# ScalarE copies v out with its bias added by a matmul; GpSimd makes the neighbour products one unit ahead

## The chip, the core and the metric

The kernel runs on one core of a Trainium2 chip. The core has five engines with a queue each: PE (TensorE, matmuls), DVE (VectorE), ACT (ScalarE), POOL (GpSimd) and SP (issues DMAs). They take their own instructions in order and wait for each other by semaphores. The metric is the time of one execution in microseconds of the device. Smaller is better.

## The reference, cut to what matters

An audio tower: a convolutional embedding, a state-space layer, a gated expert layer per sequence, a linear attention with decay, and a switch layer with 16 experts and a capacity. 32 sequences of 235 tokens with 128 features pass through it. The change touches the attention:

```python
q = jax.nn.relu(jnp.einsum('bsd,ed->bse', x_seq, Wq) + bq)
k = jax.nn.relu(jnp.einsum('bsd,ed->bse', x_seq, Wk) + bk)
v = jnp.einsum('bsd,ed->bse', x_seq, Wv) + bv
a = jax.nn.sigmoid(jnp.einsum('bsd,ed->bse', x_seq, Wa) + ba)
...
    s = a_t[:, :, None] * s + k_t[:, :, None] * v_t[:, None, :]
    z = a_t * z + k_t
    num = jnp.einsum('bi,bij->bj', q_t, s)
    den = jnp.sum(q_t * z, axis=-1, keepdims=True) + EPS
    return ((s, z), num / den)
```

## The kernel before

The work is cut into 16 units of two sequences, each padded to 256 tokens (two tiles of 128). There are three stages. Stage one (`first`, to about 200 us) does the embedding and the state-space layer. Stage two (`second`, about 200 to 475 us) does the first expert layer, the attention and the routing. The last stage multiplies each expert's rows and scatters them to the output.

In stage two an iteration `u` works on five units at once, each in another phase: `u` (expert layer and layer norm), `w = u-1` (projections to a, q, k, v), `v_ = u-2` (attention weights by levels), `y = u-3` (attention output and routing), `z = u-4` (slots and stores). So one iteration per unit is what sets the pace, and each engine runs its part of it in the order in which the code is written. There is no scheduler.

The decay between two tokens is built by doubling. At level `n` with block size 1, 2, 4, ... 64, DVE multiplies the right half of each block pair of q (`grow_q`, L1195) and the left half of k (`grow_k`, L1201) by the product of the decays of the neighbouring block, `prod[size]`. PE then multiplies small squares of k and q (`near_level` L609 for sizes below 32, `far_level` L618 for 32 and 64, and the cross matmul L725 for 128), and DVE takes the near squares in with `merge` (L1212). `products(n, size)` (L1187) makes `prod[2*size]` from pairs of `prod[size]`; there are six of them in a unit, of 256, 128, 64, 32, 16 and 8 columns, spread between other DVE work.

What the prediction's steps touch, in the order of an iteration:

- ACT: sigmoid of a (L845), then a table load and the output rows of `z` (L853), the transposed expert output (L864, L865, which signals `h2_ready`), q (L868), k (L874), the normalised rows of `u` (L881, which waits for DVE's `shift`, L1322), the copies of the near and far squares (L891, L897) and of the cross square (L902) into `attn`, and last the copy of the transposed rows u3 (L907). The next iteration begins with the other table load (L843).
- PE: the attention output AV (L661 to L664), the projection to a (L651), level 2, the expert layer (L599, L600), level 4, q, level 8, k, level 16, v (L689), levels 32 and 64, the ranks (L703 to L708), the first near squares of unit `w` (L609), the cross matmul (L725), and the transposes of u3 (L732), after which the next AV follows.
- DVE: ends its part with q times a (L1354), the last `grow_q` and `grow_k`, and the copy of v with its bias out of PSUM (L1367), of 128 rows by 644 columns.
- POOL: `h2c` (L420, waits for v), the scaled weights of the next unit (L407, L409), the slots of `z` (L429 to L446), and four indirect DMAs (L452).

The bias of v (`bvx`) has a part that is worked out from the gate's matmuls in stage one and read out by DVE at L1080, just ahead of `gT` (L1082), for which PE waits before L562.

## Time and profile before

| | |
|---|---|
| median of 3 runs | 587.65 us (586.44 to 588.78) |
| the profiled execution | 589.72 us, span 587.9 us |
| busy, of the span | PE 73%, DVE 69%, ACT 46%, POOL 42% |
| mean granted TensorE clock | 0.890 |

The profile comes from one execution, which took 2.07 us more than the median. A duration in it is that of one instruction. Instructions of one engine overlap a little at their ends, so the step from one start to the next is often shorter than the duration. A number in square brackets is idle time of the engine just before the instruction, with what ended it.

### The profile page before, as it was taken

How to read it: one execution, taken by the hardware profiler on the slowest of the kernel's cores; microseconds unless marked ns; L12 is line 12 of the kernel's file. 1: busy time of each engine (PE TensorE's matmuls, PEld its weight loads, DVE VectorE, ACT ScalarE, POOL GpSimd, SP SyncE). 2: the span in 40 equal slices, each digit the busy share in tenths (PEclk: the TensorE clock that was granted, in tenths of full speed). 3: DMA queues.
4: the chain of work that ended last, by engine and by line, in shares of the span. 5: the costliest groups of instructions: out<-in, count | busy, mean ns of one | idle time of the engine just before them, and what ended most of it. 6: DMA issues, size and time to landing. Idle time of an engine off the chain costs nothing.

```text
span 587.9 us, 14379 instructions
## 1 busy us (share of the span) xinstructions
PE 430.5 (73%) x5226; PEld 311.0 (53%) x5226; DVE 407.4 (69%) x1573; ACT 271.9 (46%) x617; POOL 247.2 (42%) x369
## 2 busy tenths in 40 slices
PE   1889999999997488878888888888874557545200
PEld 1666666656654156656666666666653437445100
DVE  6957676666765338999999999899988409535410
ACT  1222433324234277778788888788873323111000
POOL 4001011020040122345666566666444426777773
PEclk9989999999999679989999999999997679855555
DMA  5042121121210000011111111111000046111000
GB/s 176 18 161 89 45 89 47 51 84 46 66 42 1 9 11 11 13 44 45 45 39 40 39 37 38 31 39 31 26 25 25 22 128 221 44 39 34 11 20 1
DMA packets 26727, 29.15 MB, mean 50 GB/s; under 512 B 5287, under 2 KB 21269, under 8 KB 26400
## 3 DMA queue, kind: packets, MB, share of 16 engines
q1 hardware_dynamic: 21872, 23.37, 12.8%
q0 software_dynamic: 4352, 4.47, 2.9%
q8 instruction: 42, 0.69, 0.5%
q10 hardware_dynamic: 432, 0.38, 0.2%
q14 instruction: 29, 0.24, 0.1%
HBM read 15.06 MB, written 17.69 MB: 56 GB/s over the span
## 4 chain that ended last, share of the span: by engine, by line
PE 32%; DVE 27%; ACT 13%; POOL 13%; issue 12%; DMA 2%; DVEq 0%; POOLq 0%; SPq 0%
POOL out L467 11%; PE pair L509 4%; DVE k L1201 3%; PE pair L609 3%; PE pair L562 3%; PE pair L569 3%; ACT u3t L881 3%; DVE qs L1195 3%; DVE state L1140 3%; PE pair L581 2%; PE pair L651 2%; PE pair L661 2%; DVE ln_stats L1216 2%; PE pair L573 2%; DVE pay L1271 2%
## 5 line engine op out<-in xcount | busy, mean ns | idle before, releaser
L452 POOL DMA_INDIRECT slots<-pay,slot x64 | 67.2, 1050 | 22.3 <-issue 14.6
L395 POOL TENSOR_TENSOR qs<-xin 128x248 f32<-128x248 f32 x16 | 13.0, 814 | 136.2 <-DMA xin<-in_x 136.2
L467 POOL DMA_INDIRECT out<-res,u x56 | 54.9, 981 | 29.1 <-issue 16.8
L609 PEld LDWEIGHTS pair<-qs,k 128*32 128x32 f32 x2560 | 30.7, 114 | 52.6 <-DVE near L1212 40.3
L651 PE MATMUL pair<-u,wqka 128*128 128x470 f32 x96 | 51.1, 617 | 1.9 <-issue 1.0
L609 PE MATMUL pair<-qs,k 128*32 128x32 f32 x2560 | 40.1, 201 | 16.3 <-DVE near L1212 15.7
L407 POOL TENSOR_SCALAR h<-h,gbias 128x235 f32<-128x235 f32 x32 | 31.0, 970 | 34.9 <-DMA wsel<-in_we 34.9
L761 PE MATMUL pair<-wexp_c,ut 128*128 128x128 f32 x128 | 25.0, 357 | 26.9 <-DVE res L1388 26.9
L1388 DVE SCALAR_TENSOR_TENSOR res<-pair,u 128x128 f32<-128x128 f32 x56 | 15.8, 344 | 40.5 <-DMA out<-res,u 24.0
L1195 DVE TENSOR_TENSOR qs<-qs,prod 128x256 f32<-128x256 f32 x96 | 37.9, 395 | 7.5 <-PE pair L609 5.1
L420 POOL TENSOR_TENSOR h2c<-v,std 128x64 f32<-128x64 f32 x16 | 4.7, 292 | 88.3 <-DVE v L1367 77.3
L503 PE MATMUL pair<-xin,plain 128*128 128x236 f32 x128 | 31.4, 393 | 12.3 <-DVE plain L1006 12.3
L1201 DVE TENSOR_TENSOR k<-k,prod 128x256 f32<-128x256 f32 x96 | 38.6, 402 | 0.0
L761 PEld LDWEIGHTS pair<-wexp_c,ut 128*128 128x128 f32 x128 | 21.8, 258 | 30.6 <-issue 26.5
L800 ACT ACTIVATE sq<-pair 128x470 f32<-128x470 f32 x16 | 9.0, 563 | 61.1 <-PE pair L557 61.1
L618 PE MATMUL pair<-qs,k 128*32 128x32 f32 (+1 forms) x384 | 18.6, 211 | 21.2 <-DVE k L1201 15.6
L503 PEld LDWEIGHTS pair<-xin,plain 128*128 128x128 f32 x128 | 26.1, 207 | 14.2 <-DVE plain L1006 12.3
L516 PE MATMUL pair<-qs,wconv 128*128 128x234 f32 x128 | 33.1, 364 | 0.0
L509 PEld LDWEIGHTS pair<-qs,wconv 128*128 128x128 f32 x128 | 25.5, 199 | 13.3 <-issue 12.2
L509 PE MATMUL pair<-qs,wconv 128*128 128x236 f32 x128 | 32.0, 376 | 0.0
L881 ACT ACTIVATE u3t<-h,ln_shift,ln_rstd 128x128 f32<-128x128 f32 x64 | 26.4, 482 | 10.8 <-DVE ln_shift L1322 10.8
L516 PEld LDWEIGHTS pair<-qs,wconv 128*128 128x128 f32 x128 | 24.4, 191 | 12.6 <-issue 11.9
(247 smaller groups left out, 1219.1 us busy)
## 6 DMA issues: line engine op xcount, KB each, us to landing
slots<-empty SPq DMA_DIRECT2D x12, 393.0 KB, 3.5
xin<-in_x SPq DMA_DIRECT2D x15, 248.0 KB, 2.8
...
```

The costliest lines, as they stand in the source:

```text
L407: pool.tensor_scalar(own, own, gbias[:, at:at + 1], None, ALU.add)
L452: pool.indirect_dma_start(out=slots, out_offset=bass.IndirectOffsetOnAxis(ap=slot[zp][:, m:m + 1], axis=0), in_=pay[zp][:, m, :], in_offse ...
L467: pool.indirect_dma_start(out=out, out_offset=bass.IndirectOffsetOnAxis(ap=rows[e][:, m, P + 2:P + 3].bitcast(I32), axis=0), in_=res[e % R ...
L503: mm = pe.matmul(psD[:, 0:BU * LE].rearrange("p (b t) -> p b t", b=BU), wdiff[:, j, :], xin[par][:, :, 1, 2 * j:2 * j + LE], start=(j == 0 ...
L509: mm = pe.matmul(psA[:, 0:BU * LE].rearrange("p (b t) -> p b t", b=BU), wconv[:, 2 * j, :], sums[par][:, 0, :, 2 * j:2 * j + LE], start=(j ...
L516: mm = pe.matmul(psO[:, 0:BU * LO].rearrange("p (b t) -> p b t", b=BU), wconv[:, 2 * j + 1, :], sums[par][:, 1, :, 2 * j:2 * j + LO], star ...
L609: mm = pe.matmul(near_at(n, b)[32 * g:32 * g + 32, m * 32:m * 32 + 32], kk[:, at:at + 32], qq[:, at:at + 32], start=True, stop=True)
L651: pe.matmul(two(bk[bank][:, 0:W]), wqka[:, i, :], u3[wp][:, :, 0:L], start=True, stop=True)\
L761: mm = pe.matmul(bk[6 + e % 2][:, m * P:(m + 1) * P], ut[e % 2][:, m, :], wexp_c[:, e, :], start=True, stop=True)
L881: nm = act.activation(u3t[:, m, :], by_token(u)[:, m, :], ACT.Identity, scale=ln[0]["rstd"][:, m:m + 1], bias=ln[0]["shift"][:, m:m + 1])
L1195: tt(qr, qr, tl.to_broadcast(shape), ALU.mult)
L1201: last = tt(kl, kl, tr.to_broadcast(shape), ALU.mult)
```

## The change

ACT copies v out of PSUM as the last thing of its iteration, and DVE does not. Before the four v matmuls PE writes the bias into each of the two banks with one matmul of ones by `bvp`, a tile that holds the bias in three rows (rounded, and two remainders, all in bf16); the v matmuls then add to it. `bvp` is filled once in stage one by ten small DVE instructions, of which most wait for the one before, ahead of the read of `gT`. It is cleared by one memset of POOL at the start.

POOL makes all six products of unit `w` at the end of its iteration, into one of two sets of buffers, and DVE's `products` goes away. `grow_q` of unit `v_` waits for POOL's semaphore in their place. DVE's `shift` (L1322, now L1338) moves ahead of the logit, the merge of size 16 and the maximum. PE's cross matmul (now L733) moves ahead of the first near squares of unit `w`.

```diff
...
@@ -152,13 +153,15 @@
         bvx = sb("bvx", [P, VX])
+        bvr = sb("bvr", [P, 2, VX])
+        bvp = sb("bvp", [P, TPB, VX], BF16)
         u3 = [sb(f"u3{i}", [P, BU, LP]) for i in range(2)]
...
         qs = [sb(f"qs{i}", [P, BU * LP]) for i in range(2)]
-        prod = {n: sb(f"prod{n}", [P, BU * LP // n]) for n in (2, 4, 8, 16, 32, 64)}
+        prod = [{n: sb(f"prod{i}_{n}", [P, BU * LP // n]) for n in (2, 4, 8, 16, 32, 64)} for i in range(2)]
         near = sb("near", [P, NT, 32])
...
@@ -376,6 +379,7 @@
+            pool.memset(bvp[:, :, :], 0.0).then_inc(s["pads_ready"], 1)
...
@@ -453,6 +457,16 @@
                             in_=pay[zp][:, m, :], in_offset=None, bounds_check=last_slot, oob_is_err=False)\
                             .then_inc(s[f"sent{zp}"], 16)
+                if live(w):
+                    need(pool, "a_ready", w + 1)
+                    need(pool, "grown", (w - 1) * LV)
+                    block = a[wp][:, :, :].rearrange("p b t -> p (b t)")
+                    for i, n in enumerate(SIZES):
+                        need(pool, "products", w * len(SIZES) + i)
+                        pairs = block.rearrange("p (n two) -> p n two", two=2)
+                        block = prod[wp][n][:, :]
+                        pool.tensor_tensor(block, pairs[:, :, 0], pairs[:, :, 1], ALU.mult).then_inc(s["products"], 1)
             pool.wait_ge(s["prefilled"], 16 * FILLS)
@@ -685,9 +699,12 @@
                             need(pe, "k_ready", w + 1)
+                        pe.matmul(bk[half][:, 0:TPB * VX], ones_bf[:, :], bvp[:, :, :].rearrange("p t f -> p (t f)"),
+                                  start=True, stop=False, skip_group_check=True)
                         for t in range(TPB):
                             mm = pe.matmul(bk[half][:, t * VX:(t + 1) * VX],
-                                           u3[wp][:, half, t * TILE:(t + 1) * TILE], wvx[:, :], start=True, stop=True)
+                                           u3[wp][:, half, t * TILE:(t + 1) * TILE], wvx[:, :],
+                                           start=False, stop=(t == TPB - 1), skip_group_check=True)
                     mm.then_inc(s["v_mm"], 1)
@@ -710,6 +727,12 @@
                 gate(1, u - GATE_2)
+                if live(v_):
+                    need(pe, "grown", v_ * LV + 7)
+                    for b in range(BU):
+                        mm = pe.matmul(far_ps[:, 1, b * P:(b + 1) * P], kf[:, b * LP:b * LP + TILE],
+                                       qs[vp][:, b * LP + TILE:(b + 1) * LP], start=True, stop=True)
+                    mm.then_inc(s["lv128"], 1)
                 if live(w):
@@ -719,12 +742,6 @@
                         near_level(1, b, kw, qs[wp]).then_inc(s["lv1"], 1)
-                if live(v_):
-                    need(pe, "grown", v_ * LV + 7)
-                    for b in range(BU):
-                        mm = pe.matmul(far_ps[:, 1, b * P:(b + 1) * P], kf[:, b * LP:b * LP + TILE],
-                                       qs[vp][:, b * LP + TILE:(b + 1) * LP], start=True, stop=True)
-                    mm.then_inc(s["lv128"], 1)
                 if live(u):
@@ -905,6 +922,11 @@
+                if live(w):
+                    need(act, "v_mm", w + 1)
+                    need(act, "h2c_ready", w - 1)
+                    act.copy(v[wp][:, :, :].rearrange("p (b t) f -> p b (t f)", b=BU),
+                             pair[0][:, :, 0:TPB * VX]).then_inc(s["v_ready"], 1)
@@ -1077,7 +1099,18 @@
-                        dve.tensor_copy(bvx[:, P:P + E], ps[:, 3 * E:4 * E]).then_inc(s["fold_dve"], 1)
+                        then(dve.tensor_copy(bvx[:, P:P + E], ps[:, 3 * E:4 * E]))
+                        hi, mid, lo = bvp[0:1, 0, :], bvp[32:33, 0, :], bvp[64:65, 0, :]
+                        dve.tensor_copy(hi, bvx[0:1, :])
+                        dve.tensor_copy(mid, bvx[32:33, :])
+                        then(dve.tensor_copy(lo, bvx[64:65, :]))
+                        dve.tensor_tensor(bvr[32:33, 0, :], bvx[32:33, :], mid, ALU.subtract)
+                        then(dve.tensor_tensor(bvr[64:65, 0, :], bvx[64:65, :], lo, ALU.subtract))
+                        dve.tensor_copy(mid, bvr[32:33, 0, :])
+                        then(dve.tensor_copy(lo, bvr[64:65, 0, :]))
+                        then(dve.tensor_tensor(bvr[64:65, 1, :], bvr[64:65, 0, :], lo, ALU.subtract))
+                        then(dve.tensor_copy(lo, bvr[64:65, 1, :]))
+                        dve.tensor_copy(bvp[:, 1, :], bvp[:, 0, :]).then_inc(s["fold_dve"], 1)
...
@@ -1177,20 +1210,15 @@
-                def products(n, size):
-                    if not live(v_):
-                        return
-                    need(dve, "grown", v_ * LV + n)
-                    if size == 1:
-                        need(dve, "a_ready", v_ + 1)
-                    tl, tr = halves(af if size == 1 else prod[size][:, :], 1)
-                    tt(prod[2 * size][:, :], tl[:, :, 0], tr[:, :, 0], ALU.mult)
                 def grow_q(n, size):
...
                     need(dve, "grown", v_ * LV + n)
+                    if size > 1:
+                        need(dve, "products", v_ * len(SIZES) + n)
+                    else:
+                        need(dve, "a_ready", v_ + 1)
                     qr, kl, tl, tr, shape = sides(size)
@@ -1240,7 +1268,6 @@
-                products(0, 1)
...
@@ -1308,13 +1331,6 @@
                 grow_k(4, 16)
-                if live(y):
-                    after(y, 3)
-                    step(tt(r["logit"][:, :, :], r["scaled"][:, :, :], per_expert(bswitch[:, :]), ALU.add))
-                merge(4, 16)
-                if live(y):
-                    after(y, 4)
-                    step(dve.tensor_reduce(r0["top"][:, :], r["logit"][:, :, :], AX_X, ALU.max))
                 if live(u):
@@ -1322,10 +1338,16 @@
                 if live(y):
+                    after(y, 3)
+                    step(tt(r["logit"][:, :, :], r["scaled"][:, :, :], per_expert(bswitch[:, :]), ALU.add))
+                merge(4, 16)
+                if live(y):
+                    after(y, 4)
+                    step(dve.tensor_reduce(r0["top"][:, :], r["logit"][:, :, :], AX_X, ALU.max))
+                if live(y):
                     after(y, 5)
...
                     step(tt(r["shifted"][:, :, :], r["logit"][:, :, :], route(r0["top"][:, :]), ALU.subtract))
-                products(5, 32)
                 if live(y):
@@ -1361,13 +1383,6 @@
                     step(dve.reciprocal(pay[yp][:, :, P + 1], r0["total"][:, :]))
-                if live(w):
-                    need(dve, "v_mm", w + 1)
-                    need(dve, "h2c_ready", w - 1)
-                    tt(v[wp][:, :, :].rearrange("p (b t) f -> p b t f", b=BU),
-                       pair[0][:, :, 0:TPB * VX].rearrange("p b (t f) -> p b t f", t=TPB),
-                       bvx[:, :].rearrange("p (x o f) -> p x o f", x=1, o=1).to_broadcast([P, BU, TPB, VX]), ALU.add)\
-                        .then_inc(s["v_ready"], 1)
                 if live(y):
```

PE at the end of an iteration in the middle of stage two, before. L609 are the near squares of unit `w`, L725 the cross matmul of unit `v_`, L732 the transposes, L661 to L664 the attention output of the next iteration.

```order
L708 MATMUL pair<-seen,ones_bf 128x64 x4
L609 MATMUL pair<-q,k 32x32 x8
L609 MATMUL pair<-qs,k 32x32 x8
L609 MATMUL pair<-q,k 32x32 x8
L609 MATMUL pair<-qs,k 32x32 x8
L725 MATMUL pair<-qs,k 128x128 x2
L732 MATMUL pair<-cst,u3t 128x128 x4
L661 MATMUL pair<-v,attn 128x145
L662 MATMUL pair<-v,attn 128x145
```

PE at the same place after.

```order
L725 MATMUL pair<-seen,ones_bf 128x64 x4
L733 MATMUL pair<-qs,k 128x128 x2
L623 MATMUL pair<-q,k 32x32 x8
L623 MATMUL pair<-qs,k 32x32 x8
L623 MATMUL pair<-q,k 32x32 x8
L623 MATMUL pair<-qs,k 32x32 x8
L749 MATMUL pair<-cst,u3t 128x128 x4
L675 MATMUL pair<-v,attn 128x145
L676 MATMUL pair<-v,attn 128x145
```

The cross matmul, which waits for the last `grow_k`, now stands in front of the near squares and of the transposes.

DVE around the merge of size 16 of one unit, before.

```order
L1221 BN_AGGR ln_agg<-ln_stats 128x2 x4
L1195 TENSOR_TENSOR qs<-qs,prod 128x16x16
L1309 TENSOR_TENSOR r_scaled<-r_raw,ln_rstd 128x64
L1201 TENSOR_TENSOR k<-k,prod 128x16x16
L1313 TENSOR_TENSOR r_logit<-r_scaled,bswitch 128x64
L1212 COPY_PREDICATED near<-cst,pair 128x128
L1317 TENSOR_REDUCE r_top<-r_logit 128x4
L1322 SCALAR_TENSOR_TENSOR ln_shift<-ln_agg,ln_rstd 128x4
L1327 TENSOR_TENSOR r_shifted<-r_logit,r_top 128x64
L1187 TENSOR_TENSOR prod<-prod 128x8
L1331 SCALAR_TENSOR_TENSOR cand<-r_shifted,cst 128x4x16
```

DVE at the same place after.

```order
L1249 BN_AGGR ln_agg<-ln_stats 128x2 x4
L1223 TENSOR_TENSOR qs<-qs,prod_16 128x16x16
L1332 TENSOR_TENSOR r_scaled<-r_raw,ln_rstd 128x64
L1229 TENSOR_TENSOR k<-k,prod_16 128x16x16
L1338 SCALAR_TENSOR_TENSOR ln_shift<-ln_agg,ln_rstd 128x4
L1342 TENSOR_TENSOR r_logit<-r_scaled,bswitch 128x64
L1240 COPY_PREDICATED near<-cst,pair 128x128
L1346 TENSOR_REDUCE r_top<-r_logit 128x4
L1350 TENSOR_TENSOR r_shifted<-r_logit,r_top 128x64
L1353 SCALAR_TENSOR_TENSOR cand<-r_shifted,cst 128x4x16
```

`ln_shift` stands ahead of `r_logit` and the merge, and the two products (`prod<-prod`) are gone.

ACT from the far squares to the sigmoid of the next iteration, before.

```order
L897 COPY attn<-pair 64x2x2x64
L902 COPY attn<-pair 128x2x128
L907 COPY u<-pair 128x512
L843 ACT_TABLE_LOAD
L845 ACTIVATE a<-pair,cols 128x2x235
```

ACT at the same place after.

```order
L914 COPY attn<-pair 64x2x2x64
L919 COPY attn<-pair 128x2x128
L924 COPY u<-pair 128x512
L928 COPY v<-pair 128x644
L860 ACT_TABLE_LOAD
L862 ACTIVATE a<-pair,cols 128x2x235
```

The copy of v stands between the copy of u3 and the table load that the next sigmoid needs.

## Rows read from the trace of the kernel before

**Rows 1.** Windows, one unit: busy us per engine, granted clock, DMA share, GB/s.

```profile
341.30:356.20 14.90, 12.65 (x288) 9.45 (x288) 14.34 (x69) 12.18 (x31) 9.36 (x16) 1.00 0.14 38
```

**Rows 2.** Waits, 270 to 420 us: total, times, longest.

```profile
ACT a L845 <- PE pair L651: 8.9, 10, 0.9
...
DVE den L1256 <- PE pair L664: 6.3, 10, 1.5
```

**Rows 3.** Timeline of ACT, one unit: start, duration, line, idle before.

```profile
341.28 0.65 ACT L845 ACTIVATE a<-pair,cols 128x470 f32<-128x470 f32 x1 [0.91 <-PE pair L651]
...
345.05 0.36 ACT L865 COPY h<-pair 107x256 f32<-107x256 f32 x1
...
349.22 1.65 ACT L881 ACTIVATE u3t<-h,ln_shift,ln_rstd 128x128 f32<-128x128 f32 x4 [0.85 <-DVE ln_shift L1322]
...
353.01 0.36 ACT L902 COPY attn<-pair 128x256 f32<-128x256 f32 x1
353.39 0.59 ACT L907 COPY u<-pair 128x512 f32<-128x512 f32 x1
...
356.18 0.65 ACT L845 ACTIVATE a<-pair,cols 128x470 f32<-128x470 f32 x1 [0.91 <-PE pair L651]
```

**Rows 4.** Timeline of DVE, the same unit.

```profile
345.45 0.49 DVE L1216 BATCH_NORM_STATS2 ln_stats<-h 128x6 f32<-128x128 f32 x2
345.85 0.18 DVE L1187 TENSOR_TENSOR prod<-prod 128x32 f32<-128x32 f32 x1
...
349.03 0.15 DVE L1322 SCALAR_TENSOR_TENSOR ln_shift<-ln_agg,ln_rstd 128x4 f32<-128x4 f32 x1
...
351.57 0.28 DVE L1201 TENSOR_TENSOR k<-k,prod 128x128 f32<-128x128 f32 x1
...
351.86 0.80 DVE L1367 TENSOR_TENSOR v<-pair,bvx 128x644 f32<-128x644 f32 x1
```

**Rows 5.** Timeline of PE, the same unit.

```profile
338.73 0.49 PE L661 MATMUL pair<-v,attn 128*128 128x145 f32 x2 [0.28 <-ACT attn L902]
...
343.52 0.46 PE L609 MATMUL pair<-qs,k 128*32 128x32 f32 x32
...
349.14 0.45 PE L618 MATMUL pair<-qs,k 128*32 128x32 f32 x16 [0.43 <-DVE near L1212]
...
351.51 0.33 PE L609 MATMUL pair<-q,k 128*32 128x32 f32 x16
...
352.20 0.71 PE L725 MATMUL pair<-qs,k 128*128 128x128 f32 x4
352.75 0.60 PE L732 MATMUL pair<-cst,u3t 128*128 128x128 f32 x4
```

**Rows 6.** Timeline of ACT, the second unit of stage two.

```profile
218.06 0.59 ACT L907 COPY u<-pair 128x512 f32<-128x512 f32 x1 [0.75 <-PE pair L732]
...
219.97 0.65 ACT L845 ACTIVATE a<-pair,cols 128x470 f32<-128x470 f32 x1
```

**Rows 7.** Timeline around the reading of the first gate results.

```profile
151.52 0.15 DVE L1082 COPY gT<-pair 16x16 f32<-16x16 f32 x1
...
151.82 1.03 PE L562 MATMUL pair<-state,ssm_out 128*128 128x470 f32 x2 [1.17 <-DVE gT L1082]
```

**Rows 8.** Source lines: durations in ns, min/median/max.

```profile
L1187 DVE TENSOR_TENSOR prod<-prod x80: 155/176/422, 219.0 to 453.7; 128x128 f32<-128x128 f32 x16, 128x64 f32<-128x64 f32 x16, 128x32 f32<-128x32 f32 x16, 128x16 f32<-128x16 f32 x16
L1187 DVE TENSOR_TENSOR prod<-a x16: 404/409/546, 217.6 to 443.2; 128x256 f32<-128x256 f32 x16
...
L1201 DVE TENSOR_TENSOR k<-k,prod x96: 283/417/651, 220.8 to 456.5; 128x256 f32<-128x256 f32 x80, 128x128 f32<-128x128 f32 x16
...
L395 POOL TENSOR_TENSOR qs<-xin x16: 698/812/955, 6.0 to 162.3; 128x248 f32<-128x248 f32 x16
```

**Rows 9.** Timeline of POOL, the unit of rows 3.

```profile
337.85 0.29 POOL L420 TENSOR_TENSOR h2c<-v,std 128x64 f32<-128x64 f32 x1 [2.45 <-DVE v L1367]
...
348.78 0.97 POOL L452 DMA_INDIRECT slots<-pay,slot  x1 [0.30 <-issue]
```

25 lines of the change are left out of this document (11 added, 14 removed).

## The prediction

> **What bounds the kernel now.** I read the windows of one unit first. In 14.90 us DVE is busy 14.34, PE 12.65, ACT 12.18 and POOL 9.36, at a granted clock of 1.00, which is the 2.4 GHz level [rows 1]. By that view DVE is the bound, and taking work off it should pay in full. The waits say otherwise. ACT's sigmoid waits for PE 0.9 us in each of ten units, and DVE itself waits for PE's attention output (AV) 6.3 us in ten [rows 2]. An engine that waits once a unit is not alone on the path, so I followed the path through one unit in the timelines.
>
> The path from one sigmoid to the next is this. ACT starts the sigmoid at 341.28, then loads a table, writes the rows of `z` and copies the expert output, until 345.41 (345.05 + 0.36) [rows 3]. DVE takes that up at 345.45 and reaches `shift` at 349.03 and the last `grow_k` at 351.57, which ends at 351.85 [rows 4]. ACT starts the normalised rows at 349.22, having idled 0.85, and runs without a pause to the cross copy at 353.01 (0.36) [rows 3]. AV starts 0.26 after it: it stands at 338.73, which is 353.63 one unit of 14.90 later, and it waited 0.28 for the cross copy [rows 5]. The sigmoid comes 2.55 after the start of AV (338.73 to 341.28) [rows 3, 5], at 356.18. So the unit is a ring ACT, DVE, ACT, PE. PE's own queue is nearly as late: the transposes start at 352.75 and end at 353.35 [rows 5], 0.28 ahead of AV.
>
> **What leaves DVE.** The read of v (0.80) stands at 351.86, behind the last `grow_k` [rows 4], and the first product (0.41 [rows 8]) stands between it and the wait for AV. Both are in the stretch whose end is that wait. They turn into more idle time there, 0.63 now [rows 2], and give nothing. The two products behind AV give nothing either: the next stage of DVE needs PE's level 4, which starts at 343.52 behind the expert layer [rows 5], and after it the expert output that ACT ends at 345.41. Of the three products from 345.45 on, that at 345.85 (0.18 long, a step of about 0.1) is on the ring [rows 4]. The others fill a gap in which DVE would wait for its own previous result.
>
> **What moves.** `shift` comes ahead of the merge of size 16. The normalised rows and the cross copy on ACT can be 0.4 to 0.5 us earlier, but the merge is later by the step of `shift`, about 0.12, which eats the 0.1 of the product. So the levels 32 and 64 and the last `grow_k` stay where they are, at 351.85. PE's new order then counts. Before, the near squares ran from 351.51 to 352.20, while DVE still made the last `grow_k`, and the cross matmul came when its input was there [rows 5]. Now the cross matmul waits first, until 351.90 (0.05 of latency). It takes 0.55 to the next instruction (352.20 to 352.75), the near squares 0.69 (351.51 to 352.20), the transposes 0.60: they end at 353.74 [rows 5]. The cover of the last `grow_k` is gone, and ACT's copy of u3, which waits for the transposes, starts at 353.77 in place of 353.39 [rows 3]. That is 0.38 later.
>
> **What ACT gets.** The copy of v stands behind the copy of u3 and ahead of the table load. 256 columns take 0.36 and 512 take 0.59 [rows 3], so 644 take 0.59 + 132 × 0.0009 = 0.71. The bounds are 0.59 (the shorter copy) and 0.89 (the sigmoid's 0.65 for 470 columns, scaled). I take 0.71, since both rows are copies out of PSUM. From the start of the u3 copy to the sigmoid, where ACT didn't wait, it is 1.91 (218.06 to 219.97) [rows 6]. The next sigmoid then starts at 353.77 + 1.91 + 0.71 = 356.39, against 356.18. By PE it would be 353.74 + 2.55 = 356.29 at the latest, so ACT's queue decides. The unit is 0.21 longer, from 0.09 to 0.39 by the bounds of the copy. I take 0.25 for the latencies that the sum leaves out. The 0.91 that ACT idled ahead of the sigmoid [rows 3] is used up by 0.38 and 0.71. From iteration 2 to 15 there are 14 such units: 14 × 0.25 = +3.5 us (1.3 to 5.5).
>
> In iteration 1 ACT had no idle ahead of the sigmoid at all [rows 6], so the copy of v stands there in full: +0.7.
>
> **The bias.** Two bf16 matmuls of 322 columns a unit stand with those of v. The shown forms of one or two matmuls last 0.3 to 0.6 [rows 5], so the pair costs between 0 and 0.6. PE idled 0.43 between v and level 32, waiting for a merge [rows 5], and that hides it; I take 0. Without that cover it would be 0.2 a unit. The ten DVE instructions that fill `bvp` run once. They stand ahead of the read of `gT` at 151.52, on which PE waits 1.17 at 151.82 [rows 7], so they are on the path in full. Nearest are the products, 155 to 422 ns with a median of 176 [rows 8]: between 1.6 and 4.2 us. Being 161 columns wide and mostly in a chain, 0.23 each is my value: +2.3. POOL's memset comes before the first input arrives and costs nothing.
>
> **POOL.** Its unit ran from 337.85 to 349.75 (348.78 + 0.97), 11.90 us, and had idled 2.45 for v [rows 9]. The longest product is priced by the row of 248 columns, 0.81 (0.70 to 0.96) [rows 8]; five shorter ones with a floor near the 0.29 of 64 columns [rows 9] bring 1.5 to 2.2 with their waits. All six come to 2.2 to 3.2, and I take 2.6, so 14.5 in a unit of 15.15. It starts 2.4 later than before, at the end of ACT's copy, but its weights serve the unit after, and the first product is used some 4 us into the next iteration. No cost.
>
> **Where DVE does count.** In iteration 4 the second gate's steps lengthen DVE's part, and in iterations 16 and 17 there is no expert layer. There the products are on the path, about 0.4 a unit (two of 176 ns and a part of the longer ones [rows 8]): 3 × 0.4 = −1.2.
>
> **The sum** is 3.5 + 0.7 + 2.3 − 1.2 = +5.3 us, or 595.0 against the profiled execution's 589.72. That execution was 2.07 above the median of 587.65, so I expect a median of 593.0.
>
> **The rivals.**
>
> 1. The ring keeps the gain of `shift`. If the last `grow_k` comes 0.4 earlier than I have it, since DVE is less loaded, PE's queue is earlier by as much and ACT's copy of v falls into its idle time. The 0.46 by which `shift` can move then counts in 14 units: −6.4, with + 2.3 + 0.7 − 1.2 = −4.6, a time of 583.0, faster. For it: DVE's 14.34 of 14.90 [rows 1]. Against it: what precedes `grow_k` hangs on the expert output at 345.41 and on PE's round trips (level 32 waited 0.43 for its merge [rows 5]), not on DVE's load. It decides from 0.2 us of gain ahead of `grow_k`.
> 2. DVE is the bound after all. The unit falls to what PE's 12.65 with the bias allow, about 13.2: −24, and 565. The waits of rows 2 speak against it.
> 3. The copy of v and the new order just fit. The unit stays 14.90, and the sum is +1.8: 589.5, no change. It needs a copy at its lower bound and the near squares in the shadow of the AV weights.
> 4. POOL's products slow DVE. The first one would start near 351.5, just beside the last `grow_k` at 351.57 [rows 4]. That instruction's line shows 651 ns at most against a median of 417 [rows 8], so 0.23 × 14 = 3.3 more: 596.3. The Trainium skill (SBUF — State Buffer, Who interferes with whom) says that a VectorE instruction with two inputs in SBUF and a GpSimd instruction that reads SBUF take turns, the later one waiting for the whole of the other. Each of the two is such an instruction. By that rule a unit could lose up to the 0.81 of the product, and the time would be up to 604; no row before shows a wait that long, and the longest in rows 8 is 0.23.
> 5. POOL is the bound: products of 3.6 us give a unit of 15.5, 14 × 0.6 = 8.4 in place of 3.5, so 597.9. It had 2.45 idle [rows 9], and that speaks against it.
>
> **How the numbers follow.** My forecast has 0.45, rival 1 0.18, rival 2 0.03, rival 3 0.16, rival 4 0.12, rival 5 0.06. The forecast's own range is 590.5 to 596. The range of 583 to 598 holds it with rivals 3, 4, most of 5, and half of rival 1, and leaves out less than 2 in 10. Within 0.5% (2.9 us) is what a measurement of this kernel can't tell from no change. Faster is rivals 1 and 2, 0.21. The same is rival 3 and a little of the forecast, 0.20. Slower is the rest, 0.59.
>
> **What would show it.** If I am right, DVE idles about 2 us more in a unit, most of it ahead of the near squares (L1235's successor) and of `den`; ACT idles ahead of the u3 copy and no longer ahead of the sigmoid; PE idles about 0.3 between the ranks and the cross matmul; the sigmoids are 15.1 to 15.2 apart; and L562 comes some 2 us later behind the setup. Sigmoids 14.5 apart would show rival 1. A last `grow_k` of 0.5 us beside a POOL product shows rival 4, and a POOL that never waits for v shows rival 5. I am wrong if the last `grow_k` comes less than 10.3 us after the sigmoid.

## The result and the profile after

| | before | after |
|---|---|---|
| median of the runs | 587.75 us (586.44 to 588.78) | 620.74 us (620.50 to 621.41, 4 runs) |
| ratio to before, 95% interval | | 1.0564 (1.0542 to 1.0587) |
| span of the profiled execution | 587.9 us | 618.7 us |
| mean granted TensorE clock | 0.890 | 0.868 |

The ratios, here and below, leave out executions more than 1.5% above the fastest of the same kernel; this touches only one of the ten of best1 below. The changed kernel is slower by 33.0 us. The prediction was 593.0 with a range of 583 to 598: the sign is right, and the time is 22.7 us above the range. Here is the first part of the page after (busy time of each engine), and two lines of its second part, the span in 40 slices:

```profile
PE 448.0 (72%) x5258; PEld 326.4 (53%) x5258; DVE 399.9 (65%) x1471; ACT 282.8 (46%) x633; POOL 280.9 (45%) x466
...
DVE  6956666667556157878877888777777526554420
...
PEclk9989999999899589979988899888888578868655
```

DVE has 102 instructions fewer than before and is busy 65% of the span in place of 69%. The work did leave it, but the span grew. PE is busy 17.5 us longer, with 32 matmuls more. From slice 21 to slice 31, in stage two, the clock line shows an 8 in nine of eleven slices; that of before has only 9s from slice 19 to slice 30.

The start times of the sigmoids (one in each iteration) put the loss in its places:

| stretch | before | after | difference |
|---|---|---|---|
| up to the first sigmoid | 208.79 | 212.74 | +3.95 |
| iteration 1 | 11.18 | 12.00 | +0.82 |
| iterations 2 to 15 | 211.49 | 235.59 | +24.10 |
| behind the last sigmoid | 156.4 | 158.4 | +1.9 |

So 24 us of the 31 by which the profiled span grew are 14 iterations that take 1.7 longer each. The waits between 300 and 440 us (total, times, longest) say which turn has become late:

```profile
POOL h2c L424 <- ACT v L928: 23.6, 8, 3.6
...
DVE near L1263 <- PE pair L623: 13.2, 9, 1.8
ACT u L924 <- PE pair L749: 12.7, 8, 1.7
...
PE pair L733 <- DVE k L1229: 9.4, 9, 1.3
...
DVE den L1283 <- PE pair L678: 9.3, 8, 1.5
...
ACT a L862 <- PE pair L665: 0.7, 2, 0.4
```

ACT hardly waits for the sigmoid's input any more (0.7 us against 8.9 in [rows 2]), since the copy of v has filled that gap. In exchange it waits 1.6 us a unit for the transposes (L749), and PE waits about 1.0 us a unit for the last `grow_k` ahead of the cross matmul (L733). One unit, from the sigmoid at 341.24 to the next at 358.13, is 16.89 us. Its rows on DVE (start, duration, line, idle before), and two of later units:

```profile
351.15 0.93 DVE L1223 TENSOR_TENSOR qs<-qs,prod 128x128 f32<-128x128 f32 x1
352.00 0.28 DVE L1229 TENSOR_TENSOR k<-k,prod 128x128 f32<-128x128 f32 x1
...
354.61 0.29 DVE L1263 TENSOR_TENSOR near<-pair,cst 128x128 f32<-128x128 f32 x1 [1.65 <-PE pair L623]
...
357.28 0.16 DVE L1283 TENSOR_SCALAR den<-pair 128x4 f32<-128x4 f32 x1 [1.11 <-PE pair L678]
...
368.04 0.93 DVE L1223 TENSOR_TENSOR qs<-qs,prod 128x128 f32<-128x128 f32 x1
...
402.77 0.35 DVE L1223 TENSOR_TENSOR qs<-qs,prod 128x128 f32<-128x128 f32 x1
```

POOL in the same units:

```profile
351.29 0.63 POOL L469 TENSOR_TENSOR prod<-a 128x256 f32<-128x256 f32 x1
352.00 1.83 POOL L469 TENSOR_TENSOR prod<-prod 128x128 f32<-128x128 f32 x5
356.89 0.29 POOL L424 TENSOR_TENSOR h2c<-v,std 128x64 f32<-128x64 f32 x1 [3.06 <-ACT v L928]
...
368.18 0.63 POOL L469 TENSOR_TENSOR prod<-a 128x256 f32<-128x256 f32 x1
...
401.44 0.65 POOL L469 TENSOR_TENSOR prod<-a 128x256 f32<-128x256 f32 x1
```

PE in the same unit:

```profile
351.07 0.28 PE L725 MATMUL pair<-seen,ones_bf 128*128 128x64 bf16 x4
352.34 1.19 PE L733 MATMUL pair<-qs,k 128*128 128x128 f32 x4 [0.98 <-DVE k L1229]
...
354.48 1.12 PE L749 MATMUL pair<-cst,u3t 128*128 128x128 f32 x4
```

and ACT:

```profile
353.57 0.37 ACT L919 COPY attn<-pair 128x256 f32<-128x256 f32 x1 [1.22 <-PE pair L733]
355.63 0.59 ACT L924 COPY u<-pair 128x512 f32<-128x512 f32 x1 [1.69 <-PE pair L749]
356.11 0.70 ACT L928 COPY v<-pair 128x644 f32<-128x644 f32 x1
...
358.13 0.65 ACT L862 ACTIVATE a<-pair,cols 128x470 f32<-128x470 f32 x1
```

Two things are to be seen. First, the last `grow_q` takes 0.93 where the same shape took 0.28 in the unit of [rows 4]. DVE's timeline of before has there:

```profile
351.38 0.28 DVE L1195 TENSOR_TENSOR qs<-qs,prod 128x128 f32<-128x128 f32 x1
```

After, it runs from 351.15 to 352.08, and POOL's first product, 0.63 long, stands inside it from 351.29 to 351.92. The pair at 368.04 and 368.18 repeats this to the hundredth. At 402.77, where the product had started 1.33 earlier, the `grow_q` takes 0.35, but the two small instructions that stood beside that product take 0.64 and 0.58, against 0.22 and 0.16 at 350.21 and 350.34 in the unit above:

```profile
400.98 0.64 DVE L1364 TENSOR_TENSOR onehot<-cand,r_best 128x64 bf16<-128x64 f32 x1
401.54 0.58 DVE L1368 SCALAR_TENSOR_TENSOR r_base<-r_best,cst 128x4 f32<-128x4 f32 x1
```

So the delay only falls on other instructions there, and it is larger (0.84 in place of 0.65).

Second, PE's cross matmul takes 1.19 in place of 0.71, and the transposes 1.12 in place of 0.60 [rows 5], with the same tiles. The windows of the unit show why (busy us of PE, PEld, DVE, ACT, POOL, then the granted clock, DMA share, GB/s):

```profile
341.20:348.00 6.80, 6.24 (x154) 4.38 (x145) 6.54 (x32) 6.10 (x15) 5.57 (x11) 1.00 0.13 28
348.00:351.20 3.20, 2.05 (x38) 1.66 (x36) 3.13 (x16) 2.90 (x11) 2.59 (x3) 1.00 0.30 67
351.20:352.30 1.10, 0.15 (x5) 0.03 (x2) 1.10 (x4) 1.03 (x4) 1.01 (x3) 1.00 0.46 120
352.30:355.40 3.10, 3.06 (x73) 2.78 (x74) 1.35 (x8) 0.42 (x2) 1.21 (x5) 0.52 0.03 8
355.40:358.10 2.70, 2.70 (x31) 2.01 (x33) 1.52 (x8) 2.46 (x3) 1.21 (x3) 0.92 0.00 0
```

Between the ranks and the cross matmul PE is busy 0.15 of 1.10 us, and the 3.1 us behind that have a granted clock of 0.52, which is the 1.2 GHz level. They hold the cross matmul, the near squares and the transposes, all of them ahead of ACT's copy of u3.

A pause of 0.98 is not enough by itself. In the kernel before each unit has one of that length ahead of level 64, and behind it the clock stays at 1.00 in nine of the ten units that begin with the sixth to the fifteenth sigmoid:

```profile
350.57 0.68 PE L618 MATMUL pair<-qs,k 128*64 128x64 f32 x8 [0.98 <-DVE k L1201]
```

The changed kernel has the same pause there, and the one ahead of the cross matmul comes on top of it.

Cut at its marks, the unit is this:

| piece | forecast | measured |
|---|---|---|
| sigmoid to the end of the last `grow_k` | 10.57 | 11.04 |
| from there to the copy of u3 (353.77 − 351.85, and 355.63 − 352.28) | 1.92 | 3.35 |
| copy of u3 to the next sigmoid | 2.62 | 2.50 |
| unit | 15.11 | 16.89 |

So of the 1.78 that were missed 0.47 lie ahead of the end of `grow_k` and 1.43 in the stretch at 1.2 GHz, and 0.12 came back behind it. This is one profiled unit; the kernels below show what its parts are worth in time.

In stage one the ten instructions that fill `bvp` stand ahead of the read of `gT` on DVE:

```profile
151.36 0.45 DVE L1104 CAST bvp<-bvx 1x161 bf16<-1x161 f32 x1
...
154.19 0.20 DVE L1113 COPY bvp<-bvp 128x161 bf16<-128x161 bf16 x1
...
154.39 0.15 DVE L1115 COPY gT<-pair 16x16 f32<-16x16 f32 x1
```

They take 3.0 us. PE then has this row, with a wait of 4.23 against 1.17 and a duration of 1.90 against 1.03 in [rows 7]:

```profile
154.69 1.90 PE L576 MATMUL pair<-state,ssm_out 128*128 128x470 f32 x2 [4.23 <-DVE gT L1115]
```

The window behind this wait has a granted clock of 0.50; in the kernel before, the window from 151.80 to 153.00 at the same place has 1.00.

```profile
154.60:156.70 2.10, 2.01 (x3) 1.15 (x4) 0.07 (x1) 0.00 (x0) 0.00 (x0) 0.50 0.00 0
```

### The profile page after: what moved, and what is told of

It is laid out like the page before. It is cut to its first block and busy times, and to the rows that moved or that the text cites. A ratio compares the mean times of both kernels' runs of the same rounds, so it can differ in the third digit from the quotient of the medians.

```text
span 618.7 us, 14455 instructions
## 1 busy us (share of the span) xinstructions
PE 448.0 (72%) x5258; PEld 326.4 (53%) x5258; DVE 399.9 (65%) x1471; ACT 282.8 (46%) x633; POOL 280.9 (45%) x466
## 5 line engine op out<-in xcount | busy, mean ns | idle before, releaser
L456 POOL DMA_INDIRECT slots<-pay,slot x64 | 68.8, 1075 | 23.2 <-issue 13.4
L623 PEld LDWEIGHTS pair<-qs,k 128*32 128x32 f32 x2560 | 32.7, 120 | 50.9 <-DVE near L1240 38.0
L623 PE MATMUL pair<-qs,k 128*32 128x32 f32 x2560 | 42.5, 207 | 14.6 <-DVE near L1240 12.7
L1223 DVE TENSOR_TENSOR qs<-qs,prod 128x256 f32<-128x256 f32 x96 | 43.0, 448 | 11.1 <-PE pair L623 8.9
L1403 DVE SCALAR_TENSOR_TENSOR res<-pair,u 128x128 f32<-128x128 f32 x56 | 15.8, 345 | 40.7 <-DMA out<-res,u 24.1
L411 POOL TENSOR_SCALAR h<-h,gbias 128x235 f32<-128x235 f32 x32 | 28.4, 889 | 26.2 <-DMA wsel<-in_we 26.2
L1229 DVE TENSOR_TENSOR k<-k,prod 128x256 f32<-128x256 f32 x96 | 40.0, 417 | 0.0
L817 ACT ACTIVATE sq<-pair 128x470 f32<-128x470 f32 x16 | 9.0, 563 | 61.1 <-PE pair L571 61.1
L821 ACT ACTIVATE sq<-pair 128x470 f32<-128x470 f32 x16 | 9.0, 563 | 47.8 <-PE pair L583 47.8
```

Source lines behind the costliest of these rows:

```text
L411: pool.tensor_scalar(own, own, gbias[:, at:at + 1], None, ALU.add)
L456: pool.indirect_dma_start(out=slots, out_offset=bass.IndirectOffsetOnAxis(ap=slot[zp][:, m:m + 1], axis=0), in_=pay[zp][:, m, :], in_offse ...
L623: mm = pe.matmul(near_at(n, b)[32 * g:32 * g + 32, m * 32:m * 32 + 32], kk[:, at:at + 32], qq[:, at:at + 32], start=True, stop=True)
L1223: tt(qr, qr, tl.to_broadcast(shape), ALU.mult)
L1229: last = tt(kl, kl, tr.to_broadcast(shape), ALU.mult)
```

## The experiments

Theory A: the loss is PE's clock, which falls because PE, now waiting with the cross matmul ahead of the near squares, pauses there. Theory B: it is the port, that is, POOL's products hold up DVE. Theory C: it is DVE's and ACT's new load (the copy of v, the setup) in itself. The ratios are to the kernel before on the same chip, whose median was 586.6 to 587.3 in the five comparisons. The clock is the granted one from 300 to 420 us, in the middle of stage two; there before has 0.99 and the changed kernel 0.91. It is that of one execution; for best1 none is given, as its profile is of its slowest execution (595.75 us).

| kernel | median us | ratio (95%) | clock |
|---|---|---|---|
| changed kernel | 620.7 | 1.0564 (1.0542 to 1.0587) | 0.91 |
| setup_late | 619.0 | 1.0537 (1.0486 to 1.0588) | 0.91 |
| near_first | 611.4 | 1.0403 (1.0346 to 1.0461) | 0.93 |
| filler | 608.9 | 1.0369 (1.0326 to 1.0412) | 1.00 |
| no_v_copy | 607.7 | 1.0363 (1.0323 to 1.0402) | 0.91 |
| products_dve | 603.4 | 1.0246 (1.0191 to 1.0300) | 0.97 |
| gated | 601.8 | 1.0256 (1.0219 to 1.0293) | 0.96 |
| products_pool_alone | 601.6 | 1.0264 (1.0212 to 1.0315) | 0.97 |
| order_alone | 597.2 | 1.0175 (1.0138 to 1.0212) | 0.96 |
| filler_gated | 595.9 | 1.0162 (1.0120 to 1.0203) | 1.00 |
| near_products_dve | 592.7 | 1.0105 (1.0083 to 1.0127) | 1.00 |
| order_filler | 591.0 | 1.0071 (1.0046 to 1.0096) | 1.00 |
| best1 | 587.2 | 1.0023 (0.9989 to 1.0057) | – |

### One part at a time out of the changed kernel

**near_first** puts PE's cross matmul back behind the near squares:

```diff
-                if live(v_):
-                    need(pe, "grown", v_ * LV + 7)
...
                 if live(w):
                     need(pe, "qs_ready", w + 1)
...
+                if live(v_):
+                    need(pe, "grown", v_ * LV + 7)
```

> The changed kernel with PE's cross matmul (L733) put back behind the near squares of unit w; all else as changed. Theory A (the clock): PE stands still about 1 us in front of the cross matmul in each unit, its granted clock then falls to 1.2 GHz, and the cross matmul, the near squares, the transposes and the attention output run at half speed. With the near squares in front the pause is short, the clock stays at 2.4 GHz, the units are 14.8 to 15.1 us in place of 16.8, and the time is 592 to 598 us (24 less than the changed kernel). Rival B (the port): what costs is the grow_q of size 64 that waits for GpSimd's product; the order on PE then changes only the 0.3 us of lost cover, 14 times: 614 to 617 us. Rival C (ACT's queue: the copy of v ahead of the table load): the same as rival B, 614 to 617.

Measured 611.4: 9.3 us back, in between the theories. The units where the clock stays up are 15.6 long, the others 16.9. The port is to be seen on other instructions, since POOL is earlier against DVE. In its timeline POOL's first product runs from 347.29 to 348.02, and two `grow` of 256 columns around it take 0.88 and 0.69 in place of 0.42 (the first would have ended ahead of 347.29 at its usual length, so the recorded times don't explain its whole delay):

```profile
346.68 0.88 DVE L1223 TENSOR_TENSOR qs<-qs,prod 128x256 f32<-128x256 f32 x1
...
347.61 0.69 DVE L1229 TENSOR_TENSOR k<-k,prod 128x256 f32<-128x256 f32 x1
```

In the ten units from the sixth sigmoid on, PE's cross matmul never waits in this kernel, and yet the clock falls in five of them. PE's long pause is now the one ahead of level 64: in four of the ten units it is 1.7 us, for a `grow_k` that the port has made late, and in the others 0.98 as in the kernel before. The clock falls behind both. So the pause ahead of the cross matmul is not the only one that counts.

```profile
331.50 0.68 PE L632 MATMUL pair<-qs,k 128*64 128x64 f32 x8 [1.70 <-DVE k L1229]
```

**products_dve** gives the six products back to DVE, at their old places:

```diff
-                if live(w):
-                    need(pool, "a_ready", w + 1)
-                    need(pool, "grown", (w - 1) * LV)
...
+                def products(n, size):
...
+                products(0, 1)
```

> The changed kernel with the six products back on DVE, at their old places; PE's new order, shift and the copy of v by ACT as changed. Theory A with B as its trigger: the grow_q of size 64 takes 0.28 us again in place of 0.93, so PE's pause in front of the cross matmul falls from 0.98 to about 0.35 us, below what costs the clock; units of 15.0 to 15.2 us and a time of 594 to 599 us. If the clock fell for the new order alone, whatever the length of the pause: 612 to 618 us. Rival C: no change of more than 3 us but for the 0.65 us of the port in 14 units, 610 to 613.

Measured 603.4, between the ranges that were expected: 17.3 us back. Its steady units are 15.07 at the high clock, just under the 15.1 to 15.2 of the prediction's unit, and 16.3 where the clock falls.

**filler** keeps PE busy in the pause, with 12 bf16 matmuls whose result nobody reads, into a free part of the bank:

```diff
+                if live(v_) and u > 1:
+                    for _ in range(12):
+                        pe.matmul(far_ps[:, 1, 384:512], ones_bf[:, :], upper_bf[:, :], start=True, stop=True)
```

> The changed kernel with twelve bf16 matmuls of 128 columns put on PE in front of the cross matmul, written to a free part of a PSUM bank and read by nobody. They do nothing for the result. They fill the pause with some 0.8 us of work. Theory A (the clock): the clock stays at 2.4 GHz although nothing else moved, the cross matmul to the attention output take 1.8 us less, and the time is 596 to 605 us. Rivals B and C, or a path that doesn't hang on the clock: 620 us or a little more, since PE only gets work.

Measured 608.9, above the 596 to 605 expected: 11.9 us back for work that computes nothing. From 300 to 420 us the granted clock is 1.00:

```profile
300.00:420.00 120.00, 104.20 (x2187) 78.22 (x2186) 105.44 (x469) 98.32 (x232) 87.24 (x160) 1.00 0.15 35
```

The shortest units are 15.6 now, not 15.1: the port remains, as seven of its last `grow_q` show, which take 0.92 to 0.94.

**setup_late** reads `gT` and `pick` first and fills `bvp` behind them.

```diff
+                    dve.tensor_copy(gT[:, own], ps[0:E, 0:E]).then_inc(s["gate_read"], 1)
+                    if half == 0:
                         hi, mid, lo = bvp[0:1, 0, :], bvp[32:33, 0, :], bvp[64:65, 0, :]
```

> The changed kernel with the filling of bvp in stage one put behind the read of gT, on which PE waits, in place of ahead of it. Theory: of the first sigmoid's delay of 3.95 us (208.79 to 212.74) nearly all is this: 3.0 us of DVE's instructions on the path and about 1.3 us of PE at 1.2 GHz after its pause of 4.23 us. The time is 616.5 to 618 us. Rival: DVE's next instructions (h1) take the delay up instead and half of it stays: 618.5 to 620 us.

Measured 619.0, 1.8 us back, which is in the rival's range; the first sigmoid is at 210.11 and not 212.74.

**gated** lets POOL begin the products only when DVE has done its last `grow_k`, so that the first one falls beside DVE's idle time:

```diff
-                    need(pool, "grown", (w - 1) * LV)
+                    need(pool, "grown", w * LV)
```

> The changed kernel with one wait more: GpSimd begins a unit's six products only when DVE has done the last grow_k of the iteration, when DVE idles anyway. Theory (the port blocks grow_q, the longer pause then lowers PE's clock): grow_q of size 64 is back at 0.28 us, PE's pause in front of the cross matmul at about 0.4 us, units of 15.1 us at full clock with some of 16.3 at a lowered clock, as with the products on DVE: 600 to 605 us. Rival (GpSimd's instruction itself, its descriptors or its sequence, costs time wherever it stands, or GpSimd becomes the bound when it starts later): 612 to 622 us.

Measured 601.8: 18.9 us back for one number, with all the work left in place. This was expected (600 to 605). Its timelines show the product behind `grow_k` on POOL,

```profile
344.29 0.63 POOL L469 TENSOR_TENSOR prod<-a 128x256 f32<-128x256 f32 x1 [0.50 <-issue]
```

the last pair of `grow` on DVE at its old length,

```profile
343.67 0.28 DVE L1223 TENSOR_TENSOR qs<-qs,prod 128x128 f32<-128x128 f32 x1
343.87 0.28 DVE L1229 TENSOR_TENSOR k<-k,prod 128x128 f32<-128x128 f32 x1
```

and PE's pause at 0.33 in place of 0.98:

```profile
344.21 0.71 PE L733 MATMUL pair<-qs,k 128*128 128x128 f32 x4 [0.33 <-DVE k L1229]
```

So the two causes are not side by side: the port lengthens the pause, and the longer pause goes with the lower clock. The clock falls in four of the ten units from the sixth sigmoid on, against nine in the changed kernel. The forecast's pause of about 0.3 was right without the port.

**filler_gated** has both, with 8 of the fillers.

```diff
-                    need(pool, "grown", (w - 1) * LV)
+                    need(pool, "grown", w * LV)
...
+                    for _ in range(8):
```

> The changed kernel with both additions: products behind the last grow_k, and eight bf16 matmuls that do nothing in front of the cross matmul, which stays in front of the near squares. Theory: with neither the port nor the clock what is left is what the order on PE and the copy of v cost by themselves, 0.2 to 0.3 us a unit; all units 15.1 to 15.2 us at full clock, and with a stage one that is 2 to 5 us longer 592 to 597 us. Rival (something else is in the 33 us): over 600 us.

Measured 595.9, as expected. All steady units are 14.96 to 14.98 and the clock is 1.00: this is the changed kernel without port and clock, and its unit is 0.07 above the 14.90 of before. The profiled execution (593.2) has 3.4 us more of span than that of before: +4.4 ahead of the first sigmoid (213.15), −0.9 in iteration 1, and within 0.3 elsewhere. What brings the median to 595.9 no trace shows.

**no_v_copy** gives v back to DVE, with its bias added there, and drops `bvp` and the bias matmuls:

```diff
-                    act.copy(v[wp][:, :, :].rearrange("p (b t) f -> p b (t f)", b=BU),
-                             pair[0][:, :, 0:TPB * VX]).then_inc(s["v_ready"], 1)
...
+                    tt(v[wp][:, :, :].rearrange("p (b t) f -> p b t f", b=BU),
```

> The changed kernel with v and its bias back on DVE and no filling of bvp; GpSimd's products, the order on PE and shift as changed. Theory: what the copy of v and its setup cost is the 4 us of stage one and 0.2 us a unit, some 8 us of the 33, so this comes to 609 to 614 us. Rival (the products' place in GpSimd's queue depends on the copy, since GpSimd starts 2.4 us later behind it, and so the copy of v brings the products beside the last grow_q): 600 to 606 us, where GpSimd's products fall beside the levels 16 and 32 instead.

Measured 607.7, slightly under the 609 to 614 expected. The copy with its setup holds 13 of the 33 us. Of these 6.0 stand ahead of the first sigmoid, which is at 206.71; the port and the clock are still in the rest, so that it says little of the copy alone.

**near_products_dve** has the edits of near_first and products_dve together. What is left of the change is the copy of v, the setup and the earlier `shift`.

> The changed kernel with the products back on DVE and the cross matmul back behind the near squares: what is left of the change is the copy of v by ACT with its bias matmuls and the earlier shift. Theory: no port, no pause of PE, clock at 2.4 GHz; ACT's u3 copy comes where it came before, and the copy of v fits into the idle time ahead of the sigmoid, so units of 14.8 to 15.0 us, as before. The setup of stage one still costs 4 us: 590 to 594 us. Rival (ACT's longer queue is itself 0.7 us on the ring in each unit): 600 to 604 us.

Measured 592.7, as expected. Its steady units are 14.90, so the copy of v costs nothing in a unit where the near squares still cover the last `grow_k`.

### One part at a time into the kernel before

**order_alone** has just the two moves, PE's cross matmul and DVE's `shift`; products and v stay on DVE. The spare buffers and POOL's memset of `bvp` at the start stay in.

```diff
+                if live(v_):
+                    need(pe, "grown", v_ * LV + 7)
...
                 if live(w):
                     need(pe, "qs_ready", w + 1)
...
-                if live(v_):
-                    need(pe, "grown", v_ * LV + 7)
```

> The kernel before with the cross matmul ahead of the near squares and shift ahead of the logit, and nothing else: products and v on DVE, no bvp. Theory A (the pause need not be long: the order alone makes PE stand 0.3 us in each unit and lowers its clock in some): units of 14.9 to 15.0 us, three to five of them 1.2 us longer at 1.2 GHz: 589 to 595 us. Theory B (only the port's longer pause lowers the clock): 585 to 588 us, as before or a little better for the earlier shift.

Measured 597.2, a little above the 589 to 595 of theory A: the order alone (with the earlier `shift`) costs 10.2 us, with no product on POOL. It also shows something that theory A does not explain. Here are two of its cross matmuls, 15 us apart, behind the same pause:

```profile
309.19 0.71 PE L720 MATMUL pair<-qs,k 128*128 128x128 f32 x4 [0.33 <-DVE k L1205]
...
324.19 1.22 PE L720 MATMUL pair<-qs,k 128*128 128x128 f32 x4 [0.33 <-DVE k L1205]
```

and the windows around them:

```profile
311.50:313.50 2.00, 2.00 (x25) 1.31 (x27) 1.74 (x9) 1.60 (x3) 2.00 (x3) 1.00 0.02 4
...
321.00:324.00 3.00, 1.45 (x32) 1.18 (x32) 2.96 (x15) 2.90 (x10) 0.95 (x1) 1.00 0.29 73
324.00:325.50 1.50, 1.31 (x16) 1.09 (x20) 1.38 (x6) 0.86 (x4) 0.29 (x1) 0.50 0.27 74
325.50:328.00 2.50, 2.50 (x74) 2.44 (x71) 1.51 (x6) 0.81 (x2) 1.81 (x3) 0.62 0.00 1
```

After one pause of 0.33 the clock stays at 1.00 (the first matmul takes 0.71); after another it is 0.50. Of the ten units from the sixth sigmoid on, those with a mean granted clock below 1.00 are one in the kernel before, five here, four in gated and in products_dve, five in near_first, three in products_pool_alone and nine in the changed kernel; all others have 1.00. More and longer pauses go with more falls, and the length of one pause isn't all that decides. Why one unit falls and the next doesn't stays open.

**order_filler** adds six fillers to it.

```diff
+                if live(v_) and u > 1:
+                    for _ in range(6):
```

> order_alone (the kernel before with the cross matmul ahead of the near squares and shift earlier, 597.2 us) with six bf16 matmuls that do nothing in front of the cross matmul. Theory (of the 10 us that the order costs, nearly all is PE at 1.2 GHz in some units, each 1.45 us longer): the clock stays at 2.4 GHz and every unit is 14.9 to 15.0 us: 587 to 590 us. Rival (the order costs by its wait, and the clock only goes with it): 595 to 599 us.

Measured 591.0, between the two ranges: the fillers give 6.1 of the 10.2 us back. The profiled execution, the fastest (587.8), has units of 14.86 to 15.00 but for two (15.29 and 15.49), so the other 4 us are not in a steady unit there; where they are in the median stays open.

**products_pool_alone** moves only the products, with the condition of the changed kernel.

```diff
+                    need(pool, "a_ready", w + 1)
+                    need(pool, "grown", (w - 1) * LV)
...
-                def products(n, size):
```

> The kernel before with one part of the change alone: the six products on GpSimd at the end of its iteration; v on DVE, shift and PE's order as before, no bvp filled. Theory (the port): the products start right after the fourth indirect DMA, 2.4 us earlier in the unit than in the changed kernel, since v is ready earlier, beside grow_q or grow_k of size 32; one of these takes 0.6 us more, and a unit 15.2 to 15.6 us: 592 to 598 us. Rival (products on GpSimd cost nothing and DVE gains): 580 to 587 us.

Measured 601.6, above the 592 to 598 expected: +15.0 us from the products alone, although DVE has that much less to do. The three parts one by one, 10.2 (order), 15.0 (products), and 6.1 (copy of v, setup and `shift`, from near_products_dve), come to 31.3 of the 33. That they nearly add up is in part chance, as the products stand elsewhere here: in the unit around 340 us POOL starts the first one 4.3 us ahead of DVE's last `grow_q`, so that they meet other instructions. The earlier `shift` is in both the first and the last; shift_filler below shows no effect of it.

### Is there a gain in it?

**best1** has the edits of near_first, gated and setup_late together.

> Three repairs of the changed kernel together: cross matmul behind the near squares, GpSimd's products behind the last grow_k, bvp filled behind the read of gT. Theory: units of 14.8 to 15.0 us and 1 us of setup: 586 to 590 us, that is the time before, since DVE's relief is off the ring. Rival (DVE bounded the kernel before and its relief of 1.8 us a unit pays once the three costs are gone): 565 to 575 us.

Measured 587.2, as expected, ratio 1.0023 (0.9989 to 1.0057): level with before. With the port, the clock and the setup's place taken care of, all that left DVE buys nothing. That could still be a gain that ACT's copy of v used up; but best2 below has no such copy and is no faster. So DVE's load was not what set the unit.

The next kernels look for the gain elsewhere in the ring ACT, DVE, ACT, PE. **ring_best1** is best1 with ACT's output rows behind the copies of the expert output, and with PE's level 4 between the halves of the expert layer; **ring_before** makes the same two moves in the kernel before.

```diff
                 if live(u):
                     expert_ffn(u, 0)
-                    expert_ffn(u, 1)
                 level(2, 4)
+                if live(u):
+                    expert_ffn(u, 1)
```

> The three repairs together (cross matmul behind the near squares, GpSimd's products behind the last grow_k, bvp filled behind the read of gT), and the ring itself shortened: ACT copies the expert output ahead of the 1.6 us of output rows in place of behind them, and PE does level 4 between the two halves of the expert layer. Theory (the ring ACT, DVE, ACT, PE is the bound, and DVE has room now): the expert output is there about 0.4 us before DVE needs it, level 4 comes 0.3 us earlier, units of 14.4 to 14.7 us and 580 to 585 us. Rival (another wait takes its place at once, such as PE's k or v matmuls): 586 to 589 us.

> The kernel before with the same two moves and nothing else: expert output copied ahead of the output rows, level 4 between the halves of the expert layer. It is the control: DVE is as loaded as before (14.34 of 14.90 us). Theory: DVE has only 0.5 us of idle a unit to give, 582 to 586 us, at least 1 us more than the one above. Rival (the ring does not care for DVE's load): as fast as the one above. Rival (DVE bounds): 586 to 588 us, no gain.

Measured for ring_best1 596.8, 1.0174 (1.0137 to 1.0212), and for ring_before 590.7, 1.0074 (1.0046 to 1.0102). **ring_products_dve** is near_products_dve with setup_late and the same two moves.

> The kernel with v copied by ACT, shift earlier, products on DVE, cross matmul behind the near squares and bvp filled late, with the same two moves of the ring. Theory: DVE is relieved of 0.7 us a unit only, GpSimd of all; units of 14.5 to 14.8 us and 581 to 586 us. Rival (the products on DVE are on the ring once it is shorter): 586 to 589 us.

Measured 598.4, 1.0187 (1.0152 to 1.0222). In all three the theory of a gain fell. The copies of the expert output wait for PE, and q and the second table's work follow 1.65 us of output rows (timeline of ACT in ring_best1):

```profile
334.15 0.37 ACT L874 COPY h<-pair 128x256 f32<-128x256 f32 x1 [1.43 <-PE pair L614]
334.42 0.38 ACT L875 COPY h<-pair 107x256 f32<-107x256 f32 x1
334.68 1.65 ACT L881 ACTIVATE plain<-pay,r_lift,r_gain 128x128 f32<-128x128 f32 x4
```

The two moves bring ACT a pause of 1.43 ahead of the copies, and q, k and the rows behind them come later.

**best2** has the edits of no_v_copy, gated and near_first together: of the change it keeps the products on POOL, at the later point, and the earlier `shift`.

> The version to which the runs point: products on GpSimd behind the last grow_k, the earlier shift, near squares first, and v left on DVE, so neither a setup nor a longer queue on ACT. Theory: DVE is relieved of the products alone, the ring loses the 0.1 us of one product and keeps its order: units of 14.7 to 14.9 us, 583 to 587 us, level with the kernel before or up to 0.5% faster. Rival (GpSimd starting its products late becomes the bound or blocks v's read): 588 to 594 us.

Measured 589.5, 1.0049 (1.0028 to 1.0070), where 583 to 587 was expected. Its interval overlaps that of best1, so the two are not told apart; in its profile the clock falls in two of the ten units from the sixth sigmoid on, which are 16.0 long, the others of the steady ones 14.65 to 14.87.

**before_filler** is the kernel before with eight fillers behind level 32, against the few units in which its own clock falls (one of the ten above); **shift_filler** has the earlier `shift` as well.

```diff
                 level(5, 32)
+                if live(v_):
+                    for _ in range(8):
+                        pe.matmul(far_ps[:, 1, 384:512], ones_bf[:, :], upper_bf[:, :], start=True, stop=True)
```

> The kernel before with eight bf16 matmuls that do nothing put behind level 32, where PE waits 1 us for a grow_k in each unit; nothing else. Theory (the clock falls behind the thinnest stretch of PE, in the kernel before too, in about one unit in six): no unit at a lower clock, and the time is 2 to 4 us less, 583 to 586 us. Rival (the fillers delay level 64, or the lowered units have another cause): 587 to 590 us.

> The same eight matmuls in the kernel before with the earlier shift, and nothing else of the change (near squares first, products and v on DVE). Theory: the earlier shift frees ACT 0.4 us a unit, PE's queue gives 0.1 to 0.2 of it back, so 1 to 3 us less than before_filler: 581 to 585 us. Rival (merge and level 32 are later by the shift's step and the ring stays as it is): the same as before_filler within 1 us.

Measured 587.6, 1.0004 (0.9986 to 1.0021), and 587.0, 1.0005 (0.9986 to 1.0025). Both are inside their rivals' ranges: neither the fillers nor `shift` gain anything there. No version beat the kernel before.

## Why the prediction was wrong, step by step

**Right.** The reading that DVE isn't the bound: best1 shows it. The waits that move (DVE ahead of the near squares and of `den`, ACT ahead of u3 and not ahead of the sigmoid, POOL still waiting for v), the copy of v (0.71 forecast, 0.70 measured), and the bias matmuls at nothing (near_products_dve, 14.90). The unit built from the structure alone was forecast at 15.15, of which 15.11 is the sum of its pieces; products_dve has 15.07 at the high clock, and filler_gated 14.97. In filler_gated the three pieces of the table are 10.38, 2.09 and 2.50 where 10.57, 1.92 and 2.62 were forecast, so the agreement is partly one of misses that cancel. The last `grow_k` starts 10.10 after the sigmoid there, under the 10.3 that the prediction named as a sign of being wrong; in the changed kernel the port hides this (10.76).

**Right by luck: iteration 1.** +0.7 was forecast and +0.82 measured, but not for the reason given. ACT's queue with the copy of v did not set the next sigmoid, which waited for PE in an iteration whose granted clock is 0.78:

```profile
224.74 0.65 ACT L862 ACTIVATE a<-pair,cols 128x470 f32<-128x470 f32 x1 [0.78 <-PE pair L665]
```

near_first, with the same copy and a clock of 0.95 there, took 10.25, less than the 11.18 of the kernel before, whose clock there is 0.81.

**Wrong: "14 × 0.25 = +3.5".** This term measured +24.1. Two things were missing in it.

- **The port was a rival at 0.23 a unit and a chance of 0.12, and it was there in full.** The bound was taken from the longest `grow_k` in [rows 8], which had met other POOL work by chance. In the unit above it was 0.65 (0.28 to 0.93), on the `grow_q` just ahead of the last `grow_k`. The Trainium skill (SBUF — State Buffer, Who interferes with whom) has a VectorE instruction with two inputs in SBUF and a GpSimd instruction that reads SBUF take turns for whole instructions, the later one waiting. The row agrees in size, 0.65 more beside a product of 0.63, and not in who waits: by the recorded starts DVE was ahead by 0.14 and still took the delay. The prediction had placed the first product within 0.3 us of its place and knew the rule; it gave the rule's 604 as a tail and went by the largest row. In the kernel before, POOL was at its indirect DMAs or waiting for v while DVE did the last `grow` of a unit ([rows 9] against [rows 4]), so no row there shows a product beside it. But the rule's own sum of 604 falls short too, since it lacks what follows.
- **PE's clock had no term at all.** The prediction took every duration on PE at the 1.00 of [rows 1], and it named the cost of the new order as 0.38 a unit. It saw that PE would idle about 0.3 ahead of the cross matmul and priced only the delay. The pause was 0.98 with the port's help, on top of the 0.98 ahead of level 64, and the 3.1 us behind it ran at 0.52, which is 1.43 more to the copy of u3. Filler, which takes away the clock's part alone, gives back 11.9 us; gated, which takes away the port and with it most of the falls, 18.9.

The two work on each other, so the removals don't add up: order, products, and the copy with its setup give back 9.3, 17.3 and 13.0, which is 39.6 of 33.0.

**Wrong in size: the setup, +2.3.** The ten instructions took 3.0 us, not 2.3; the rest up to 3.95 goes with PE at the low clock behind a wait of 4.23 (0.87 more for L576 alone). The upper bound of 4.2 was meant for the instructions alone, and the kernels with the same setup have their first sigmoid anywhere from 211.1 to 214.1 us, up to 5.3 later than before. What spreads them stays open.

**Wrong: "3 × 0.4 = −1.2".** Nothing of it is seen. Iteration 4 went from 17.70 to 20.19, and behind the last sigmoid 1.9 us were lost. filler_gated has 16.76 in iteration 4, but near_products_dve, with the products on DVE, has 16.79, so it isn't the products that make the difference.

**The rivals.** Rival 4 was right in kind, though its sign, a last `grow_k` of 0.5 us, didn't come: that one took 0.28, and the `grow_q` ahead of it 0.93. Rival 1 (the gain of `shift`) is refuted by shift_filler, best1 and best2, rival 2 by best1, rival 5 by POOL's wait of 3.06 for v. Rival 3 (the unit stays at 14.90) holds for the copy of v with the old order (near_products_dve, 14.90) and nearly with the new one (filler_gated, 14.97), but only without the port and the low clock.
